# A transformer block on one core: second norm's upper part, router logits and two turned heads moved between engines and banks

## The diff under test

Four things move.

1. `h2` writes only `h2_t`. The upper part is made by `h2_upper`, one ACT copy of 512 columns from `h2_t` in SBUF, placed behind the exponentials that followed `h2`. The router on PE waits for `h2_t` alone. `h2_t` is now overwritten only after `h2_lo` of the chunk before.
2. `r_take` goes from DVE to ACT: in `late(1)` behind `out_t`; for chunk 2's rows between the two pairs of exponentials of the last slot; for chunk 3's in unit 7 of the second FFN chunk.
3. `route_a` on DVE is now `r_top` alone and goes from `late(1)` to `late(2)`, so that only `h2_lo_of` stays in `late(1)`. In chunk 3 `route_c` goes from `late(3)` to `late(4)`.
4. The last two heads of the attention phase are turned into `ps_s[2]` and `ps_s[3]`, and their turns don't wait for an exponential.

```diff
+        def turn_bank(i, n):
+            if i * STEPS + n < NCHUNK * STEPS - PAIR:
+                return ps_t[n % PAIR]
+            return ps_s[PAIR + n % PAIR]
 ACT
-            def h2(c, parts=(0, 1)):
+            def h2(c):
                 act_e.wait_ge(s["ln2t_done"], c + 1)
-                for k in parts:
-                    dst, done = ((h2_t[:], "h2t_ok"), (of_chunk(h2_hi, c), "h2hi_ok"))[k]
-                    for b in range(BPC):
-                        last = affine(dst[:, seq_cols(b)], ps_m[:, seq_cols(b)], c * BPC + b,
-                                      mod_t[:, CB1, :], mod_t[:, SB_, :])
-                    last.then_inc(s[done], 1)
+                if c:
+                    act_e.wait_ge(s["h2lo_ok"], c)
+                for b in range(BPC):
+                    last = affine(h2_t[:, seq_cols(b)], ps_m[:, seq_cols(b)], c * BPC + b,
+                                  mod_t[:, CB1, :], mod_t[:, SB_, :])
+                last.then_inc(s["h2t_ok"], 1)
+            def h2_upper(c):
+                act_e.wait_ge(s["h2t_ok"], c + 1)
+                nc.scalar.activation(of_chunk(h2_hi, c), h2_t[:], ACT.Copy).then_inc(s["h2hi_ok"], 1)
+            def r_take(c):
+                act_e.wait_ge(s["r_done"], c + 1)
+                if c:
+                    act_e.wait_ge(s["struck_ok"], c)
+                nc.scalar.activation(lg[:, :, 0:E], ps_m[:, 0:TT * E].rearrange("p (t e) -> p t e", t=TT),
+                                     ACT.Copy).then_inc(s["lg_ok"], 1)
 in late(i, q), after out_t(i - 1, 1)
+                if q == 1 and i > 1:
+                    r_take(i - 2)
 in chunk(i), after the second pair of exps
+                    if q == 0 and i > 1:
+                        h2_upper(i - 2)
+                    if q == 6 and not nxt:
+                        h2_upper(i - 1)
 after the last chunk
             exps(NCHUNK - 1, QUADS - 1, 0)
+            r_take(NCHUNK - 2)
             exps(NCHUNK - 1, QUADS - 1, 1)
 in the FFN, i == 1
-                        if u in (4, 5):
-                            h2(c, (u - 4,))
+                        if u == 4:
+                            h2(c)
+                        if u == 5:
+                            h2_upper(c)
+                        if u == 7:
+                            r_take(c)
 DVE
             def route_a(c):
-                r_take(c)
                 r_top(c)
                     if q == 1:
-                        route_a(i - 2)
                         h2_lo_of(i - 2)
                     if q == 2:
+                        route_a(i - 2)
                         route_b(i - 2)
-                    if q == (4 if nxt else 3):
+                    if q == 4:
                         route_c(i - 2)
 PE
-                    if i or n >= 2:
+                    if (i or n >= 2) and turn_bank(i, n) in ps_t:
                         pe.wait_ge(s["exp_done"], i * STEPS + n - 1)
             def router(c):
                 pe.wait_ge(s["h2t_ok"], c + 1)
-                pe.wait_ge(s["h2hi_ok"], c + 1)
```

More of the change, by code:

```diff
@@ L337, in exps @@
                         act_e.wait_ge(s["pv_done"], i * QUADS + n // QUAD - 1)
-                    nc.scalar.activation(pr[:, n % RING, :, :].rearrange("p a b -> p (a b)"), ps_t[n % 2][:],
+                    nc.scalar.activation(pr[:, n % RING, :, :].rearrange("p a b -> p (a b)"), turn_bank(i, n)[:],
                                          ACT.Exp, scale=-1.0).then_inc(s["exp_done"], 1)
@@ L556, in h2_lo_of @@
                                         ALU.subtract).then_inc(s["h2lo_ok"], 1)
[L560 to L563, removed]
             def r_top(c):
@@ L830, in turn @@
                             at = kt * SEQ + qt * P
-                            last = mm(ps_t[n % 2][:, at:at + P], sc[:, n % RING, qt, kt * P:kt * P + P], id_f[:],
+                            last = mm(turn_bank(i, n)[:, at:at + P], sc[:, n % RING, qt, kt * P:kt * P + P], id_f[:],
                                       transpose=True)
```

## The computation

```
h = layernorm(x) * (1 + ca) + sa
scores = (q . k) * scale * exp(-alpha * |i - j|);  attn = softmax(scores)
x = x + ga * ((attn @ v) @ Wo.T + bo)
h = layernorm(x) * (1 + cb) + sb
shared = silu(h @ Sg) * (h @ Su) @ Sd
probs = softmax(h @ Wr);  cw = the two largest probs per token, 0 elsewhere
routed = sum over experts of (silu(h @ wg) * (h @ wu) @ wd) * cw[expert]
x = x + gb * (routed + shared)
```

## Where the time went without the edit

| | us |
|---|---|
| median of 3 runs (lowest, highest) | 262.88 (261.08, 263.11) |
| the profiled execution | 262.54 |
| its span, first to last instruction | 260.7 |
| busy in the span: PE, DVE, ACT, POOL | 233.9, 186.8, 167.2, 184.6 |
| attention phase, chunks 1, 2 and 3 | 37.0 each |

### Profiler output for the unedited kernel

One profiled execution on the slowest core, in us unless ns is written; L12 is line 12 of the kernel. 1 busy time (PEld: TensorE's weight loads), 2 busy tenths in 40 slices (PEclk: granted clock), 3 DMA queues, 4 the chain that ended last, 5 costly groups with the idle time before them and its releaser, 6 DMA issues.

```text
span 260.7 us, 5829 instructions
## 1 busy us (share of the span) xinstructions
PE 233.9 (90%) x1838; PEld 169.1 (65%) x1838; DVE 186.8 (72%) x793; ACT 167.2 (64%) x328; POOL 184.6 (71%) x333
## 2 busy tenths in 40 slices
PE   1868999999999989999899798999999997999982
PEld 1536666766668657667577565667768875877751
DVE  1378889997678879789777868375756796656741
ACT  4343978758765879575966477666577658555641
POOL 8028989999987999788969599133675455355570
PEclk9995999999999999999999979999999999999998
DMA  5936301740006700017564000022323410056011
GB/s 151 300 156 167 78 1 23 189 117 3 1 0 143 182 4 3 0 24 182 130 180 145 3 5 0 3 85 100 111 77 121 156 46 3 5 166 198 3 40 40
DMA packets 16142, 21.76 MB, mean 83 GB/s; under 512 B 2992, under 2 KB 7472, under 8 KB 15984
## 3 DMA queue, kind: packets, MB, share of 16 engines
q1 hardware_dynamic: 16112, 21.39, 29.5%
HBM read 12.34 MB, written 1.18 MB: 52 GB/s over the span
## 4 chain that ended last, share of the span: by engine, by line
PE 61%; DVE 14%; POOL 11%; ACT 6%; issue 4%; DMA 1%; POOLq 0%; SPq 0%; ACTq 0%; DVEq 0%
PE bank L781 61%; POOL sc L257 8%; DVE sc L612 7%; POOL act_lo L282 2%; ACT pr L338 1%; DMA wmod_sb<-in_w_mod 1%; ACT h_t L293 1%; DVE act L752 1%; ACT L474 1%; ACT act_hi L457 1%; POOL rstd L232 1%; DVE qk L531 1%; DVE gate_u L746 1%; DVE mx L612 1%; DVE x_all L549 1%
## 5 line engine op out<-in xcount | busy, mean ns | idle before, releaser
L257 POOL TENSOR_SCALAR sc<-sc,mx 128x256 f32<-128x256 f32 x256 | 121.2, 492 | 24.3 <-DVE mx L612 24.1
L612 DVE CUSTOM_DVE_ANT_0 sc<-bank,decay 128x256 f32<-128x256 f32 x256 | 91.6, 419 | 17.8 <-PE bank L781 17.4
L338 ACT ACTIVATE pr<-bank 128x512 f32<-128x512 f32 x128 | 69.5, 595 | 24.8 <-PE bank L781 24.7
L282 POOL TENSOR_TENSOR act_lo<-act,act_hi 128x512 fp32r<-128x512 f32 x36 | 46.4, 1292 | 42.7 <-ACT act_hi L457 42.7
L781 PE MATMUL bank<-id_f,sc 128*128 128x128 f32 x512 | 70.9, 283 | 4.7 <-POOL sc L257 2.5
L781 PEld LDWEIGHTS bank<-id_f,sc 128*128 128x128 f32 x512 | 58.8, 145 | 17.8 <-POOL sc L257 8.6
L746 DVE TENSOR_TENSOR gate_u<-bank,cwb 128x512 f32<-128x512 f32 x32 | 22.1, 690 | 25.8 <-PE bank L781 25.2
L781 PE MATMUL bank<-pr,v_one 128*32 128x256 f32 x512 | 35.1, 393 | 0.0
L474 ACT ACTIVATE bank<-bank 128x512 f32<-128x512 f32 x32 | 18.6, 582 | 25.4 <-PE bank L781 25.3
L752 DVE TENSOR_TENSOR act<-gate_u,bank 128x512 f32<-128x512 f32 x36 | 24.8, 688 | 5.2 <-PE bank L781 2.3
L781 PE MATMUL bank<-h_hi,wgu_hi 128*128 128x512 f32 x72 | 28.5, 395 | 0.0
(11 more groups left out here) (98 smaller groups left out, 271.3 us busy)
## 6 DMA issues: line engine op xcount, KB each, us to landing
cwb<-cw_dram SPq DMA_DIRECT2D x64, 128.0 KB, 3.0
qk_st<-qk SPq DMA_DIRECT2D x60, 128.0 KB, 2.7
wgu_sb<-in_w_gu SPq DMA_DIRECT2D x1, 1152.0 KB, 7.3
out_dram<-x_all SPq DMA_DIRECT2D x4, 256.0 KB, 2.6
x_all<-in_x SPq DMA_DIRECT2D x1, 768.0 KB, 6.6
wd_sb<-in_w_d SPq DMA_DIRECT2D x1, 576.0 KB, 8.4
x_all<-in_x SPq DMA_DIRECT2D x1, 256.0 KB, 3.0
wmod_sb<-in_w_mod SPq DMA_DIRECT2D x1, 256.0 KB, 3.5
```

The source lines that it names most:

```text
L257: last = nc.gpsimd.tensor_scalar(sc[:, n % RING, t, :], sc[:, n % RING, t, :], -1.0, mx[:, n % RING, t:t + 1], ALU.mult, ALU.add)
L282: nc.gpsimd.tensor_tensor(act_lo[:, u % FR, :], act[:, u % FR, :], act_hi[:, u % FR, :].bitcast(F32), ALU.subtract).then_inc(s["alo_ok"], 1)
L338: nc.scalar.activation(pr[:, n % RING, :, :].rearrange("p a b -> p (a b)"), ps_t[n % 2][:], ACT.Exp, scale=-1.0).then_inc(s["exp_done"], 1)
L612: last = nc.vector.tensor_tensor_reduce(sc[:, n % RING, t, :], ps_s[n % SB][:, t * SEQ:t * SEQ + SEQ], decay[:, t, :], 1.0, NEG, ALU.mult, ...
```

## On the chip

The kernel now needs 1.5% less time.

The changed kernel takes 258.22 us (median of 6 runs, 257.92 to 258.44) against 263.0 for the kernel before (6 runs, 260.99 to 263.12): ratio 0.985, 95% interval 0.982 to 0.988. The forecast was 258.3. Its profiled execution took 258.44 us with a span of 256.6, against 262.54 and 260.7. Three later executions of the kernel before, of 299, 378 and 557 us, were disturbed and are left out of every figure.

The account below looks back on a forecast made before the run. PE, holding 61% of the chain that ended last, was taken as the bound, so only its idle counts. Savings of 2.7 + 1.5 + 0 = 4.2 us from 262.54 gave 258.3 us, range 257.1 to 261.4.

Parts of the forecast that it names:

- What bounds, and who holds the turns: Whole kernel and slot 1 turns: PE is the bound; its three idles of 1.28 to 1.29 us wait for ACT.
- The count of POOL's heads: First turn of chunk 2: at 0.46 us per instruction POOL had head 0 ready at 90.3, so PE waited for ACT.
- The rival with POOL as the bound: Slot 1: POOL holds PE's turns, two of three places give nothing; 260.3 us, chance 0.15.
- The upper part behind the exponentials: Three turns: without two h_hi instructions before the exponentials, 0.90 us each, 2.7 us saved (2.1 to 2.8).
- Logits by ACT, `r_top` a slot later: Router steps in attention and FFN: ACT's copy fits its idle and r_top's move has slack; price 0.
- The copy's source: Upper part's copy on ACT: 623 ns from SBUF, 598 ns from PSUM; hidden, so the sum stays.
- `route_c` a slot later: Chunk 3, slots 4 to 6: PE's idle falls from 1.71 to 0.6 us; 1.5 us saved, 1.1 if the clock falls.
- DVE's slot 5: Chunk 3: with route_c in front of them, slot 5's heads on DVE gain only 0 to 0.4 us.
- The clock: Behind slot 5's idle in chunk 3: the fall costs PE 1.7 us; with 0.6 us of idle, no fall expected.
- The banks: Last two heads of the attention phase in score banks: their turn shows no wait, so 0 saved.
- The rival in which DVE takes the second part back: Chunk 3: route_c delays slot 5, the clock falls, ACT's new steps cost their upper ends; 260.2 us, chance 0.13.
- The slower rival: New PE idle before slot 6's scores, chunk 3: three clock falls of 1.7 us give 263.8 us; chance 0.08.

Follow-up runs that it names:

- e1: The kernel before with only the upper part copied from SBUF behind the exponentials, the router waiting for h2_t alone; 258.69 us, ratio to before 0.990.
- e2: The kernel before with one line changed: route_c in slot 4 of chunk 3 in place of slot 3; 261.09 us, ratio 0.997.
- e4: The changed kernel with the logits copied by DVE again, in front of h2_lo in slot 1, r_top staying a slot later; 258.02 us.
- e7: The changed kernel with route_c back in slot 3 of chunk 3; 258.99 us beside 258.09 for the changed kernel.
- e9: The kernel before with PE's idle in slot 5 of chunk 3 filled by three 512-column matmuls whose results nobody reads; 261.89 us.
- e12: The kernel of e7 with four heads of chunk 2 turned twice, giving PE more work before its slot 5 idle; 260.83 us.
- e3: The changed kernel with the last two heads turned into the old two banks, behind their exponentials again; 258.24 us.
- e8: The changed kernel itself, unchanged, run again on another chip; 258.09 us.

## Afterwards

### Why the prediction was right, and where one of its steps was not

**What bounds, and who holds the turns.** Right. The count of POOL's heads said ACT; e1 took the ACT instructions away and the idles went, at the places that bore POOL's name too. The rival with POOL as the bound gave 260.3 and fell.

**The upper part behind the exponentials: forecast 2.7 us (2.1 to 2.8).** Right, mechanism and size. Measured 2.67 us: e2, which lacks it, against the changed kernel. With the start 0.31 later, the three turns won 0.90 (93.10 to 92.51), 0.90 and 0.89 us. The copy took 0.65 us, not 0.62, and held the next exponentials to 93.25, 0.74 behind their turn, which cost nothing. The lead passed through both chunks.

**Logits by ACT, `r_top` a slot later: forecast 0.** Right: e4, and e7 equal to e1. The logits took 0.22 us; the row of `router_exp` gave 0.26. The wait of DVE for the logits at the end of the phase was 2.06 us and cost nothing.

**The copy's source.** The copy from SBUF took 0.65 us, against 0.60 for a copy of the same size from PSUM. The Trainium skill ("ScalarE: Activation LUTs", step-by-step part) calls ScalarE closer to PSUM; it says so for the place where a result is written, and the prediction carried it over to the source. The difference of 0.05 us has that direction, but the two copies also differ in the form of their output, so its cause isn't shown. It was hidden either way.

**`route_c` a slot later: forecast 1.5 us with the clock.** This is the step that failed, though its sum came out: "So this place gives 1.5 us with the clock kept ..., 1.1 us if it falls all the same". In the profiled executions the stretch from slot 5's scores on gave 1.1 and then 0.7 us, 1.8 in all, inside "1.5 (up to 1.8)". But what the line is worth by itself is 0.3 to 0.4 us (e7 against the changed kernel), just the "0 to 0.4 us" that I had put for DVE's slot 5. The sum had priced PE's path, 1.1 us of idle and a fall taken as fixed. With the clock at its upper level DVE sets slot 6's scores in both kernels: from slot 5's scores to slot 6's it is 4.0 us in e7 (146.88 to 150.90) and 4.7 in the changed kernel, so 0.7 of the 1.1 us that PE gains in slot 5 are waited off in slot 6. The other 1.4 us are the clock's: the ruler to slot 7 is 70.96 in the profiled execution of before, and 67.34 + 0.40 + 1.82 = 69.56 without the fall.

**The clock.** I tied the fall to the idle of 1.7 us in slot 5 and took it for fixed. The idle has a share: filled (e9), no execution in 12 was low, and cut to 0.6 us (e2), 1 in 12. It isn't enough: in e1 and e7 the same idle stands there and 2 of 17 executions were low at most (the one of e1 has a mean clock of 0.984 beside 0.985 and 0.989 in its main group), and with 1.7 us of PE work put before it (e12) 6 of 12 were low again. With 14 of 36 for the kernel before on the same two sets, these counts make it likely, but don't prove, that both parts of the change take the fall away, the one by closing the idle, the other by moving it in time. Why its place in time would matter stays open, and so does whether the idles at the turns had a share besides: e12 has none of 1.3 us and reached the share of before, which speaks against it.

For the forecast this means: against executions of before with the upper clock the change is worth 2.67 + 0.3 to 0.4 = 3.0 us, which the two main groups bear out (261.1 against 258.1 in the middle). Against the profiled execution it is 4.4. The median of 263.0 came from six runs of which four were of the slow group, as the profiled one was; on the other chips the medians of before were 261.3 to 262.6. That is luck in part: the time of the changed kernel was forecast rightly because the sum began at an execution with the fall and counted it as won.

**The banks: forecast 0.** Right (e3).

**The rival in which DVE takes the second part back (260.2).** It had one half of the truth: `route_c` gives only 0.3 to 0.4 us once the clock is kept. But `route_c` took 0.69 us beside POOL (146.98 to 147.67), no longer than before, the two ACT steps cost nothing, and the clock did not fall.

**The slower rival.** Its sum took 3.9 us as won besides the clock, where the parts make 3.8 (2.7 + 1.1). Three falls more never came: of the 24 executions of the changed kernel, e3, e4 and e8, the slowest took 260.2 us.

### What to carry to other kernels

When the profile names an engine as releaser, count that engine's instructions back to the one that the wait is for; where a queue runs on without a gap its last instruction ends near every wait. Here an instruction in front of an exponential cost its place in ACT's row at each turn where PE waited, and nothing behind it, even when the copy itself is no cheaper: look first for what can stand behind. And before a stall's worth is summed, ask whether the profiled execution has the clock of most executions: list their times with their clocks, price the edit for each group, and follow the engine that waits next, since time won before one wait can be waited off at the following one.

### What the runs showed of the hardware

- After an idle of 1.71 us PE's clock fell to 1.2 GHz in the one profile that shows it. Executions with the lower mean clock were 36 of 80 and 6 of 12 with the scores behind that idle at 148.5 us, 2 of 17 with them at 146.7 to 146.9. The low ones of before and e12 lie 1.5 to 2 us above the others.
- The same 512-column subtraction of two SBUF tensors on DVE took from 0.69 to 1.80 us in one execution. The shortest lay between POOL's blocks (at 94.9), but one of 0.96 (131.1) and the one of 1.80 (158.3) both ran beside POOL's subtractions; what sets the length isn't shown.

```profile
L582 DVE TENSOR_TENSOR h_lo<-h_t,h_hi x4: 689/991/1803, 94.9 to 202.3; 128x512 fp32r<-128x512 f32 x4
```

- The start of the program, where all kernels have the same code, shifts the first head of chunk 2 between 87.2 and 90.0 us. The latest had the lower clock for most of 24 to 30 us (0.51 granted), the earliest, of e2, had 1.00 there.
